# An adaLN transformer layer: weighted probabilities and values kept in PSUM, a rounding on ScalarE, TensorE's scores and projections in turn by batch

**Trace summary.** How to read it: one execution, slowest core, us unless ns; L and a number is a source line. 1 busy time by engine, 2 the same in 40 slices (tenths; PEclk the granted TensorE clock), 3 DMA queues, 4 the chain that set the end, 5 groups by cost and what they waited for, 6 DMA issues and landing times. The chain is left out here.

```text
span 266.1 us, 5351 instructions; the slowest of 8 cores (263.1 to 266.1 us)
## 1 busy us (share of the span) xinstructions
PE 246.7 (93%) x1942; PEld 237.0 (89%) x1942; DVE 190.7 (72%) x399; ACT 145.0 (54%) x387; POOL 143.7 (54%) x152
## 2 busy tenths in 40 slices
PE   7799988899997989999999999896999999999994
PEld 7699968788886889999999999895999999999993
DVE  1465899999999888888897786749755774333364
ACT  2268646966686475876748578372744423223231
POOL 2325584878788263642534525796839753333320
PEclk9979999999999999999999999999999999999999
DMA  6998222424244000022020000205200001000001
GB/s 130 309 296 294 79 85 83 155 68 170 79 160 158 4 1 0 0 81 79 4 79 2 1 2 0 81 0 161 79 0 2 0 4 39 2 0 2 1 1 39
DMA packets 5786, 18.17 MB, mean 68 GB/s; under 512 B 896, under 2 KB 1408, under 8 KB 5632
## 3 DMA queue, kind: packets, MB, share of 16 engines
q1 hardware_dynamic: 5616, 17.84, 20.8%
q10 hardware_dynamic: 144, 0.00, 0.0%
HBM read 17.31 MB, written 0.52 MB: 67 GB/s over the span
## 5 line engine op out<-in xcount | busy, mean ns | idle before, releaser
L1378 POOL TENSOR_TENSOR wsum_lo<-wsum,wsum_hi 128x256 fp32r<-128x256 f32 (+1 forms) x24 | 22.1, 920 | 45.0 <-ACT wsum_hi L844 37.6
L827 ACT ACTIVATE probs<-ps_s,negmax 128x256 f32<-128x256 f32 x64 | 29.9, 475 | 5.2 <-DVE negmax L1051 5.2
L1369 POOL TENSOR_TENSOR qk_lo<-raw_chunk,qk_hi 128x512 fp32r<-128x512 f32 x16 | 22.9, 1433 | 10.9 <-ACT qk_hi L805 10.9
L1051 DVE TENSOR_REDUCE negmax<-ps_s 128x2 f32<-128x512 f32 x32 | 21.3, 684 | 7.9 <-PE ps_s L137 7.8
L1401 POOL TENSOR_TENSOR first_weighted<-glu,weightT 128x256 f32<-128x256 f32 x14 | 11.3, 808 | 27.8 <-DVE glu L1183 27.8
L1369 POOL TENSOR_TENSOR vo_lo<-raw_chunk,vo_hi 128x512 fp32r<-128x512 f32 x16 | 21.0, 1312 | 6.2 <-ACT vo_hi L805 6.2
L1065 DVE SCALAR_TENSOR_TENSOR wsum<-probs,rinv,half_sum 128x256 f32<-128x256 f32 x32 | 20.5, 641 | 3.4
L819 ACT CAST values_hi<-values 128x256 fp32r<-128x256 f32 (+1 forms) x24 | 11.3, 472 | 20.7 <-DVE values L1078 20.6
L1369 POOL TENSOR_TENSOR late_lo<-raw_chunk,late_hi 128x512 fp32r<-128x512 f32 x16 | 22.2, 1404 | 0.0
L135 PE MATMUL ps_o<-values_hi,vo_hi 128*128 128x256 f32 x64 | 18.5, 290 | 2.5 <-DVE values_lo L1082 2.2
L1188 DVE TENSOR_TENSOR v_lo<-second_weighted,v_hi 128x256 fp32r<-128x256 f32 x14 | 8.3, 592 | 15.7 <-ACT v_hi L888 15.7
(11 more groups left out here) (284 smaller groups left out, 1024.6 us busy)
## 6 DMA issues: line engine op xcount, KB each, us to landing
raw_chunk<-heads SPq DMA_DIRECT2D x15, 512.0 KB, 4.3
raw_chunk<-ffn SPq DMA_DIRECT2D x12, 512.0 KB, 3.3
mod_rest_sb<-mod_rest SPq DMA_DIRECT2D x1, 1024.0 KB, 12.4
x_sb<-x_tok SPq DMA_DIRECT2D x2, 256.0 KB, 5.1
mod_first_sb<-mod_first SPq DMA_DIRECT2D x1, 512.0 KB, 7.2
raw_chunk<-heads SPq DMA_DIRECT2D x2, 256.0 KB, 8.4
x2T<-x_chan SPq DMA_DIRECT2D x1, 512.0 KB, 12.9
yT<-y_out SPq DMA_DIRECT2D x4, 128.0 KB, 1.8
```

The lines of the kernel that those rows point to most:

```text
L827: nc.scalar.activation(probs[:, j, t, :], ps_s[j][:, t * S:(t + 1) * S], ACT.Exp, bias=negmax[:, n:n + 1], accum_out=rowsum[:, n:n + 1]).t ...
L1051: nc.vector.tensor_reduce(negmax[:, j * QT:(j + 1) * QT], ps_s[j][:].rearrange("p (q s) -> p q s", q=QT), AX.X, ALU.max, negate=True).then ...
L1369: nc.gpsimd.tensor_tensor(lo, source, hi.bitcast(F32), ALU.subtract).then_inc(w_lo_ready, 1)
L1378: nc.gpsimd.tensor_tensor(wsum_lo[:, columns(i)], flat[:, columns(i)], wsum_hi[:, columns(i)].bitcast(F32), ALU.subtract).then_inc(wsum_lo ...
```

**Timings so far.**

| | us |
|---|---|
| time, median of 3 runs (lowest, highest) | 268.16 (267.3, 269.29) |
| the profiled execution's own time | 267.85 |
| its span, slowest core | 266.1 |
| spans of all cores | 263.1 to 266.1 |
| busy: TensorE matmul | 246.7 (93%) |
| busy: VectorE | 190.7 (72%) |
| busy: ScalarE | 145.0 (54%) |
| busy: GpSimd | 143.7 (54%) |

**Task.**

```python
mod = (_silu(L0_c) @ L0_wmod).reshape(L0_c.shape[0], 6, 1, -1)
sa, ca, ga, sb, cb, gb = (mod[:, 0], ..., mod[:, 5])
h = _layernorm(x, axis=-1) * (1 + ca) + sa
qkv = jnp.einsum('bsh,hf->bsf', h, w_qkv)             # 16 heads of 128
scores = jnp.einsum('bhqd,bhkd->bhqk', q, k) / jnp.sqrt(jnp.float32(D_HEAD))
probs = jax.nn.softmax(scores, axis=-1)
values = jnp.einsum('bhqk,bhkd->bhkd', probs, v)      # = v times the column sums of probs
x = x + ga * (values @ w_o)
h = _layernorm(x, axis=-1) * (1 + cb) + sb
x = x + gb * ffn(h)      # gated feed-forward, low-rank experts, 2 of 8 by token
```

**Patch.** For steps 0 to 7 the probabilities of a batch's first 128 rows are written over the scores in PSUM (`ps_s[j]`), their weighted form goes to the same place, and the second weighing reads it there. The products of v and the column sums overwrite v in PSUM (`ps_v`) and are read there by both parts of their split. The rounding of `wsum` to `wsum_hi` moves from VectorE to ScalarE, between the weight splits. Since PSUM now holds the probabilities until they are weighed, scores of a batch wait for that batch's sums of the step before (`wsum_ready`) instead of the exponentials. TensorE makes scores and the next projection batch by batch in steps 0 to 6: scores 0, projection 0, scores 1, projection 1. The value projection waits for `values_lo` of the step before instead of `values`.

```diff
+        def values_of(i):
+
+            return (ps_v if i < FULL else values)[:, columns(i)]
+
+        def first_probs(i, j):
+
+            return ps_s[j][:, 0:S] if i < FULL else probs[:, j, 0, :]
...
-            def project(i):
+            def project(i, those=None):
...
-                for j in batches(i):
+                for j in those or batches(i):
...
-            def scores(i):
-
-                at_least(pe, probs_ready, QT * BATCHES_BEFORE[i])
-                for j in batches(i):
+            def scores(i, those=None):
+
+                if i > FULL:
+                    pe.wait_ge(probs_ready, QT * BATCHES_BEFORE[i])
+                for j in those or batches(i):
+                    if 0 < i <= FULL:
+                        pe.wait_ge(wsum_ready, BATCHES_BEFORE[i - 1] + j + 1)
...
-                at_least(pe, values_ready, i)
+                at_least(pe, values_lo_ready if i <= FULL else values_ready, i)
...
             for i in range(NSTEPS):
-                scores(i)
-
-                for n in PROJECTED[i]:
-                    project(n)
+                if i < FULL - 1:
+                    for b in range(NB):
+                        scores(i, [b])
+                        project(i + 1, [b])
+                else:
+                    scores(i)
+                    for n in PROJECTED[i]:
+                        project(n)
...
-                nc.scalar.copy(values_hi[:, columns(i)], values[:, columns(i)]).then_inc(values_hi_ready, 1)
+                nc.scalar.copy(values_hi[:, columns(i)], values_of(i)).then_inc(values_hi_ready, 1)
...
-                    nc.scalar.activation(probs[:, j, t, :], ps_s[j][:, t * S:(t + 1) * S], ACT.Exp,
+                    target = first_probs(i, j) if t == 0 else probs[:, j, t, :]
+                    nc.scalar.activation(target, ps_s[j][:, t * S:(t + 1) * S], ACT.Exp,
...
+                late = todo[1:] if i < FULL else todo
                 if i >= FULL:
                     split_wsum_hi(i)
-                for piece in todo[1 if i < FULL else 0:]:
+                for piece in late[:2]:
+                    split_hi(piece)
+                if i < FULL:
+                    split_wsum_hi(i)
+                for piece in late[2:]:
                     split_hi(piece)
...
-                nc.vector.tensor_scalar(half[:, j, :], probs[:, j, 0, :], rinv[:, j * QT:j * QT + 1], None, ALU.mult).then_inc(half_ready, 1)
+                share = first_probs(i, j) if i < FULL else half[:, j, :]
+                nc.vector.tensor_scalar(share, first_probs(i, j), rinv[:, j * QT:j * QT + 1], None, ALU.mult).then_inc(half_ready, 1)
...
-                nc.vector.scalar_tensor_tensor(wsum[:, j, :], probs[:, j, 1, :], rinv[:, j * QT + 1:j * QT + 2], half[:, j, :],
+                nc.vector.scalar_tensor_tensor(wsum[:, j, :], probs[:, j, 1, :], rinv[:, j * QT + 1:j * QT + 2], share,
                                                ALU.mult, ALU.add).then_inc(wsum_ready, 1)
-
-            def split_wsum_hi(i):
-                dve.wait_ge(wsum_ready, BATCHES_BEFORE[i + 1])
-                at_least(dve, c_ready, i)
-                flat = wsum[:].rearrange("p j s -> p (j s)")
-                nc.vector.tensor_copy(wsum_hi[:, columns(i)], flat[:, columns(i)]).then_inc(wsum_hi_ready, 1)
...
-                nc.vector.tensor_tensor(values[:, columns(i)], ps_v[:, columns(i)], colsum[:, columns(i)], ALU.mult).then_inc(values_ready, 1)
+                nc.vector.tensor_tensor(values_of(i), ps_v[:, columns(i)], colsum[:, columns(i)], ALU.mult).then_inc(values_ready, 1)
...
-                nc.vector.tensor_tensor(values_lo[:, columns(i)], values[:, columns(i)], values_hi[:, columns(i)].bitcast(F32),
+                nc.vector.tensor_tensor(values_lo[:, columns(i)], values_of(i), values_hi[:, columns(i)].bitcast(F32),
                                         ALU.subtract).then_inc(values_lo_ready, 1)
...
-                if i < FULL:
-                    split_wsum_hi(i)
```

**Predicted.** VectorE was taken to bound the two-batch steps at 8.5 us, TensorE at 7.5 after the change: 1.0 us for each of seven or eight steps, less 1 to 2, about 6 us less; 262.0 us, range 259.3 to 266.0.

**Effect.** Change in run time: -3.7%.

The changed kernel takes 257.85 us (median of 4 runs, 256.69 to 258.99) against 267.73 us (4 runs, 266.81 to 269.29) for the kernel before in the same comparison: a ratio of 0.9625, 95% interval 0.956 to 0.969, so 9.9 us less. The span of the slowest core is 256.2 us, after 266.1. Cores differ by the clock that TensorE is granted; over all runs on record, the cores with a mean granted clock of 0.998 or more have a median span of 252.8 us in the changed kernel (6 cores) and 263.3 us in the kernel before (86 cores), 10.6 us less.

A forecast was written before the change was run, and what follows sets the result against it.

The forecast's parts named there:

- Who sets the step: Two-batch steps: VectorE fills nearly all of 8.5 us; the change takes it to 6.4, so TensorE's 7.5 us sets the step.
- The weighing: VectorE's two weighing operations, twice a step, lose one SBUF operand or all: 0.2 us less each, 0.8 in all.
- The step that failed: Gain over the two-batch steps: 1.0 us for each of seven or eight, less 1 to 2 for first, last and new waits.
- The single-batch steps: Steps after the two-batch ones: they already fill TensorE and just start earlier.
- The cast: Rounding of wsum_hi, once a two-batch step: its move takes 0.43 us from VectorE; ScalarE takes it over, with room.
- The order by batches: Scores wait for that batch's sums of the step before; the projection between batches gives 12 units, 1.4 us, of cover.
- The rival: Weighing keeps its durations; ring between second scores, with ScalarE's casts, reaches 8.9 us: 3 us slower, 271 us; slower by over 1% 0.06.

**Why the prediction was wrong: right cause, gain sized too small.**

The prediction said 262.0 us, 259.3 to 266.0, faster; the time was 257.85 us. The direction held, the size did not: 9.9 us came where 6 were forecast.

**Who sets the step.** It said that VectorE fills an 8.5 us step while TensorE needs 7.5, and that the change takes VectorE below that. This held. The step is 7.5 us after (22.5 us for three), TensorE is busy 8.00 of 8.00 us, and VectorE needs 6.4 us. The main cause of the measured gain is that VectorE's weighing no longer waits for GpSimd: with GpSimd's weight subtractions cut to an eighth in the kernel before, and VectorE's program untouched, its three long operations fell from 770, 817 and 1308 ns to 393, 505 and 725, the step fell to 7.5 us, and the stretch from step 0 to step 10 took 63.4 us, exactly as with the change (74.2 before). (That kernel's own time was 266.55 us: in most of its executions some cores ran at a lower clock, in the profiled one mostly ahead of step 0's sums.) With the probabilities alone put back in SBUF the kernel took 269.35 us, no better than before; with the values alone put back it took 258.73 us, so it is the weighing that counts. Of the wait for GpSimd the prediction says nothing: it put the lengths down to where the operands lie.

**The weighing.** It put 0.2 us less on each of the four weighing operations of a step, 0.8 in all; measured are 2 x (0.28 + 0.34) = 1.2 us. Too little, but without effect, since TensorE already sets the step. That its sum for VectorE, 6.4 us, is also the measured one is luck: the 0.3 us of reciprocals that it left out about make up for it. `values_lo` was put at 0.68 us and is 0.685.

**The step that failed: the first and last steps, and what follows them.** It took 1.0 us for each of seven or eight steps, took 1 to 2 off "for the first and last of them and for new waits", and put nothing on the single-batch steps. That is 6 us. From the column sums of step 0 to those of step 10 the measured gain is 74.2 - 63.4 = 10.8 us. Between the sums of steps 2 and 5 the price was right: 25.6 - 22.5 = 3.1 us in three steps. The ends gave more than the mean, not less. The two intervals before gave 17.2 - 13.6 = 3.6 us. The two behind, from step 5 to step 7, gave 2.9: on the way into the single-batch steps TensorE projects one batch in place of two, 52 units x 0.1165 = 6.1 us, while VectorE still weighed both batches, and that interval fell from 8.5 to 6.3 us, 2.2 and not 1.0 (6.1 us with GpSimd's work cut in the kernel before, which agrees). The mean of 8.5 us a step hid this: the eight casts of the kernel before lie 8.0, 9.9, 8.5 or 8.6 four times, and 7.4 us apart (timeline of its slowest core). Why the first two intervals gave 3.6 us is open. A 128x4 operation on the modulation there fell from 1.26 to 0.17 us, but with GpSimd's work cut it still took 1.28 and the two intervals came to 13.6 us all the same.

**The single-batch steps.** It said that they already fill TensorE. That is true from step 10 on (3.8 us a step in both kernels, 103 matmuls in 12.00 us in both); of the intervals before, 5.7 and 4.4 us (steps 8 to 10) fell to 5.1 and 3.8, the last 1.2 us of the gain. It came as well with GpSimd's work cut and with the values back in SBUF (8.9 us for the two), so the place of the values is not its cause; which part of the change is stays open.

**The cast.** It counted the cast's move as 0.43 us of VectorE. With the cast alone put back on VectorE the step was 8.0 us and the kernel took 262.97 us, because the cast then took 1.23 us in the mean behind GpSimd, and TensorE had new waits. It is a needed part, of a price that the old trace could not show. On ScalarE it also ties that engine's order to VectorE's last sum; by the waits this cost about 0.9 us a step with the probabilities back in SBUF, where VectorE was late.

**The order by batches.** It credited 1.4 us of cover for the new wait. Alone, the order gave nothing (269.01 us, ratio 1.0011); undone alone (260.65 us) it cost 0.8 us from step 0 to step 10 and 1.6 us by the ratios to the kernel before, the loss all in the first steps, and the two-batch step stayed at 7.5 us: the cover was hardly needed.

**The rival.** It named a ring from the second scores over both weighings back to the next second scores, 8.9 us a step if the weighing kept its length. The weighing did not keep it, and TensorE waited 0.3 us in all in the stretch of these steps. The step was 8.9 us with the probabilities back in SBUF, but that is chance: scores there wait for exponentials and not for the weighing, and the waits run through ScalarE's order instead.

What stays open: the parts don't add up, as each matters only while VectorE is over 7.5 us or its results are late. The cast on ScalarE alone, and the probabilities in PSUM alone, were not run, so the share of each is not known.

**What to carry to other kernels.**

Compare the shortest and the longest of an operation of one shape before believing its mean: if VectorE's SBUF operations end just after a GpSimd instruction does, part of their time is a wait, and moving one operand to PSUM (or shortening GpSimd's instructions) can buy it back, here 0.3 us on each weighing and 0.6 on `values_lo`. Once the bound of a step moves to another engine, go through the steps at both ends one by one: where the new bound has less to do than in the middle, the gain can be larger than the mean, as here 2.2 us against 1.0. Price an operation that moves between engines by what would run beside it in its new or old place, not by its length in the trace at hand.

**What the hardware showed that was not expected.**

- The wait for the other engine grows with the other's instruction and not with one's own: a VectorE operation on 128x4 elements took 1.26 us in the kernel before (1.25 on the slowest core, where it ended 0.02 us after GpSimd's 1.26 us `wsum_lo`) and 0.17 us in the changed kernel; a cast of 0.43 us took up to 1.56 us. The first weighing ends 0.15 us after the GpSimd instruction it meets, whether that one is 1.3 us long or 0.32.
- It works both ways: GpSimd's 128x512 subtraction took 1.74 us behind `values_lo` and 1.47 behind a `wsum` that had begun first, against 1.28 to 1.30 with nothing in its way.
- PSUM is the slower place for an operation left alone: the first weighing takes 0.35 us in SBUF when nothing holds it up and 1.42 us when GpSimd does, two times in one step (timeline of the kernel with the probabilities back in SBUF, below), and 0.49 us in PSUM. It wins since the 0.49 does not grow: the 16 of the changed kernel take 492 to 494 ns. The Trainium skill, page "VectorE: DVE Perf Modes", section "Why PSUM operands drop a tier", has any PSUM operand keep VectorE out of the mode that uses both SBUF read ports; the two durations agree.

```profile
50.53 0.35 DVE L1083 TENSOR_SCALAR half_sum<-probs,rinv 128x256 f32<-128x256 f32 x1
...
52.17 2.58 POOL L1383 TENSOR_TENSOR early_lo<-raw_chunk,early_hi 128x512 fp32r<-128x512 f32 x2 [1.55 <-ACT early_hi L820]
52.19 1.42 DVE L1083 TENSOR_SCALAR half_sum<-probs,rinv 128x256 f32<-128x256 f32 x1
```
